# An attention pass over graph edges: the last of four message columns is weighed on ScalarE instead of VectorE

**Profiler page.** The page is one execution under the profiler, slowest core; times in us unless marked ns, Lnnn a source line. Parts: engine busy times, 40 slices in busy tenths (PEclk is TensorE's granted clock), DMA queues, the critical chain, the costliest instruction groups (busy, mean ns, idle before and its releaser), DMA issues. The chain is left out here.

```text
span 1951.4 us, 33614 instructions
## 1 busy us (share of the span) xinstructions
PE 1424.6 (73%) x9767; PEld 1115.2 (57%) x9767; DVE 1568.9 (80%) x3357; ACT 870.6 (45%) x1676; POOL 1068.6 (55%) x1168
## 2 busy tenths in 40 slices
PE   1301999737778778888778787777877777578988
PEld 0201333226666666666666666666666665248978
DVE  6546577766989999999999998999999998855454
ACT  0000788824444554455544444455554453212640
POOL 0530254567777777777777777777777770000000
PEclk9755555555989999999999899999999998888999
DMA  1211254456556555656655555655656562730000
GB/s 42 29 34 46 106 212 184 200 179 174 166 169 184 171 172 169 183 169 171 180 172 166 167 167 164 178 167 171 180 171 172 169 173 48 290 140 2 2 2 18
DMA packets 95186, 275.97 MB, mean 141 GB/s; under 512 B 33173, under 2 KB 37566, under 8 KB 90490
## 3 DMA queue, kind: packets, MB, share of 16 engines
q0 software_dynamic: 57504, 164.51, 31.8%
q1 hardware_dynamic: 37512, 109.31, 14.5%
HBM read 191.11 MB, written 83.89 MB: 141 GB/s over the span
## 5 line engine op out<-in xcount | busy, mean ns | idle before, releaser
L778 POOL DMA_INDIRECT att_ring<-message_table,l_msg_col x864 | 929.9, 1076 | 286.8 <-issue 257.8
L811 PE MATMUL att_part<-att_val,att_oh 128*128 128x265 f32 x1728 | 499.6, 437 | 188.3 <-ACT att_oh L923 135.8
L811 PEld LDWEIGHTS att_part<-att_val,att_oh 128*128 128x128 f32 x1728 | 345.1, 210 | 282.8 <-ACT att_oh L923 196.2
L876 ACT CAST att_windows<-att_cnt 128x500 f32 x405 | 232.2, 573 | 583.2 <-PE att_cnt L831 567.8
L996 DVE TENSOR_TENSOR att_val<-att_ring,att_ex 128x1056 f32<-128x1056 f32 x216 | 269.6, 1248 | 0.0
L801 PE MATMUL att_xd<-l_node,att_ohT 128*128 x1728 | 249.5, 290 | 24.9 <-issue 23.0
L801 PEld LDWEIGHTS att_xd<-l_node,att_ohT 128*128 128x128 f32 x1728 | 222.2, 201 | 33.9 <-issue 33.3
L988 DVE TENSOR_TENSOR g_sums<-g_sums,att_part 128x265 f32 x432 | 183.2, 424 | 47.1 <-PE att_part L811 37.2
L831 PE MATMUL att_cnt<-att_cell_h,att_lane_h 128*128 128x100 bf16 x1620 | 220.9, 268 | 0.0
L519 PE MATMUL msg_pm<-msg_w,l0t_xT 64*128 64x512 f32 x200 | 174.4, 1066 | 32.0 <-DMA msg_w<-in_L_gnn_rel_weight 23.2
L831 PEld LDWEIGHTS att_cnt<-att_cell_h,att_lane_h 128*128 128x128 bf16 x1620 | 145.1, 116 | 34.1 <-issue 9.6
(11 more groups left out here) (344 smaller groups left out, 2046.6 us busy)
## 6 DMA issues: line engine op xcount, KB each, us to landing
matrix<-att_windows SPq DMA_DIRECT2D x81, 525.0 KB
message_table<-msg_row SPq DMA_DIRECT2D x25, 1460.0 KB, 4.9
tail_matrix<-matrix SPq DMA_DIRECT2D x8, 1950.0 KB, 21.8
att_ring<-message_table,l_msg_col POOLq DMA_INDIRECT x864, 3.3
tail_matrix<-matrix SPq DMA_DIRECT2D x2, 1975.0 KB, 17.6
att_brk<-breaks SPq DMA_DIRECT2D x27, 64.5 KB
att_some<-some_break SPq DMA_DIRECT2D x54, 0.5 KB
l0t_x<-in_x SPq DMA_DIRECT2D x1, 768.0 KB
```

The source lines that it names most:

```text
L778: pool.indirect_dma_start(out=ring[:, t % RING, j, :], out_offset=None, in_=g.msg_dram[:, :], in_offset=bass.IndirectOffsetOnAxis(ap=g.msg ...
L811: m = pe.matmul(part[j][:, 0:OUTC], oh32[:, p % 2, 2 * j + h, :], val[:, p % 2, 2 * j + h, :], start=(h == 0), stop=(h == 1))
L876: act.copy(windows[:, bass.ds(at, BANKW)], cnt[r % 2][:, 0:BANKW]).then_inc(evacuated, 1)
```

**Timings so far.**

- median of 3 runs: 1947.83 us (1945.4 to 1949.38)
- profiled execution: 1953.22 us, its span 1951.4 us
- busy share of the span: TensorE, VectorE, ScalarE, GpSimd: 73%, 80%, 45%, 55%
- busy from 1200 to 1600 us (400 us): TensorE, VectorE, ScalarE, GpSimd: 317.45, 379.50, 201.39, 308.57 us
- granted TensorE clock, 400 to 800 and 1200 to 1600 us: 0.85 and 0.95 of full speed
- TensorE's `sums` waited for ScalarE's `oh32` (400 to 1650 us): 135.8 us, 121 times
- TensorE's `sums` waited for VectorE's add: 16.2 us, 24 times
- ScalarE's `empty_bank` waited for TensorE's counts: 567.8 us, 255 times
- GpSimd's gathers waited for "issue" / for VectorE's weighing: 257.8 us / 20.5 us

**Computes.**

```python
score = leaky_relu(jnp.einsum('ed,ehd->eh', diff_t, av))
m = jax.ops.segment_max(score, dst, num_segments=N)
ex = jnp.exp(score - m[dst])
...
w = alpha * lam
num = jax.ops.segment_sum(w[..., None] * msg_h, dst, num_segments=N)
den = jax.ops.segment_sum(w, dst, num_segments=N) + EPS
```

**Patch.** VectorE's `weigh` is cut to the first three columns of a step. A new function `weigh_last` on ScalarE does the fourth: four `activation` copies of 128 x 66 elements, one for each head, with `ex` as the scale of each partition. In ScalarE's turn it stands behind the first `empty_bank` (and the phase work) and ahead of `ohT` and `oh32`. A semaphore `last_ready` joins `val_ready` wherever that was waited for: in GpSimd's gather, in `sums`, and ahead of the writing of `ex`.

```diff
@@ gpsimd
                 if t >= RING:
                     pool.wait_ge(val_ready, t - RING + 1)
+                    pool.wait_ge(last_ready, t - RING + 1)
@@ tensor
             def sums(p):
                 pe.wait_ge(val_ready, p + 1)
+                pe.wait_ge(last_ready, p + 1)
@@ scalar
+            def weigh_last(p):
+
+                b, k = p // BS, p % BS
+                if k == 0:
+                    act.wait_ge(ex_ready, b + 1)
+                if p >= 2:
+                    act.wait_ge(part_ready, 2 * (p - 1))
+                act.wait_ge(landed[p % RING], 16 * S * (p // RING + 1))
+                c = k * S + S - 1
+                for h in range(H):
+                    at = MSG0 + h * HEAD
+                    ins = act.activation(val[:, p % 2, S - 1, h * HEAD:(h + 1) * HEAD], ring[:, p % RING, S - 1, at:at + HEAD], ACT.Copy,
+                                         scale=ex[:, b % 2, h, c:c + 1])
+                ins.then_inc(last_ready, 1)
+
...
                     if b >= 2:
                         act.wait_ge(val_ready, BS * (b - 1))
+                        act.wait_ge(last_ready, BS * (b - 1))
...
+                if 0 <= p < STEPS:
+                    weigh_last(p)
                 if u < STEPS:
                     act.wait_ge(turned_ready, u + 1)
@@ vector, weigh
-                dve.tensor_tensor(val[:, p % 2, :, 0:MSG].rearrange("p j (h c) -> p j h c", h=H),
-                                  ring[:, p % RING, :, MSG0:ROW].rearrange("p j (h c) -> p j h c", h=H),
-                                  ex[:, b % 2, :, k * S:(k + 1) * S].rearrange("p h c -> p c h").unsqueeze(3).to_broadcast([P, S, H, HEAD]),
+                n = S - 1
+                dve.tensor_tensor(val[:, p % 2, 0:n, 0:MSG].rearrange("p j (h c) -> p j h c", h=H),
+                                  ring[:, p % RING, 0:n, MSG0:ROW].rearrange("p j (h c) -> p j h c", h=H),
+                                  ex[:, b % 2, :, k * S:k * S + n].rearrange("p h c -> p c h").unsqueeze(3).to_broadcast([P, n, H, HEAD]),
                                   ALU.mult).then_inc(val_ready, 1)
```

More of the change, by code:

```diff
@@ L706, in attention @@
         (primed, static_loaded, oh_ready, turned_ready, ohT_ready, oh32_ready, xd_ready, qd_ready, products,
-         val_ready, part_ready, part_taken, hot_ready, counted, evacuated, flushed, block_loaded, block_done) = (
+         val_ready, last_ready, part_ready, part_taken, hot_ready, counted, evacuated, flushed, block_loaded, block_done) = (
             s.sem(n) for n in ("primed", "static_loaded", "oh_ready", "turned_ready", "ohT_ready", "oh32_ready", "xd_ready",
-                               "qd_ready", "products", "val_ready", "part_ready", "part_taken", "hot_ready",
+                               "qd_ready", "products", "val_ready", "last_ready", "part_ready", "part_taken", "hot_ready",
                                "counted", "evacuated", "flushed", "block_loaded", "block_done"))
```

**Predicted.** VectorE fullest, GpSimd's gathers nearly filling the pass, a TensorE-ScalarE loop without slack: 2.1 us less 1.2 us a block, 24 us over 27 blocks, trimmed to 10 us, gave 1958 us, between 1928 and 1995.

**Effect.** Change in run time: +5.2%.

The changed kernel takes 2047.91 us in the median (2042.17 to 2063.59, 4 runs) beside 1948.61 us for the kernel before: a ratio of 1.052 (95% interval 1.045 to 1.059), about 99 us slower. The forecast was 1958 us.

A forecast was written before the change was run, and what follows sets the result against it.

The forecast's parts named there:

- The direction and the round trip: TensorE and ScalarE's loop in the edge pass closes in 4.25 us without slack; kernel slower, chance 0.57.
- The price of the copies: Four ScalarE copies of 66 columns between empty_bank and oh32: about 0.21 us each, some 0.7 us a step.
- The three turns: Three steps of eight in the edge pass take the added 0.7 us in full, 2.1 us a block.
- The relief: VectorE's weighing falls 0.31 us a step, at most 67 us; about 1.2 us a block comes back.
- The sum: Whole edge pass: net 0.9 us a block, times 27 blocks 24 us; more like 10 us after start and drain.

**Why the prediction missed.**

**The cause.** The forecast was 1958 us, half a per cent slower; the kernel took 2047.91 us beside 1948.61 us, 5.2% slower. The change put 0.97 us of ScalarE's copies into every turn of a round trip between TensorE and ScalarE: the sums (one-hots times weighed messages), the counts behind them, ScalarE's emptying of the counts' bank, its two widening copies (the turned one-hots, then the one-hots of the next step), and the next sums, which wait for the second of those. With the same copies moved behind that second copy, out of the round trip, the kernel took 1949.29 us, the time of the kernel before (ratio 0.999, 0.997 to 1.002). With the copies left where the change has them but their results unused, and VectorE unrelieved, it took 2051.88 us (ratio 1.050, 1.045 to 1.055). So the place of the copies is the whole loss of 99 us, and neither ScalarE's added work (230 us), nor the added waits, nor the hand-over to TensorE and GpSimd.

**The direction and the round trip: right.** The prediction said that three turns of eight have no slack and would take the copies in full, and that TensorE's own work would cover the rest. Turn by turn that is what happened. In three turns of each block of eight the sums had started 0.05 to 0.14 us after the widened one-hots; those turns grew by 1.14, 0.87 and 1.59 us. In the other five they had started 0.73 to 1.29 us after; those turns changed by -0.33 to +0.20 us.

**The price of the copies: too low, 0.7 us for what measured 0.97 us.** The prediction took 0.21 us a copy, between a copy of 4 columns at 164 ns and an exponential of 128 columns at 251 ns. One of 66 columns lasts 340 ns, and four in a row hold back the next instruction by 0.96 to 0.98 us, 0.24 us each. Both of its models read PSUM and had a constant scale; these copies read SBUF and take their scale from a column of SBUF. The Trainium skill, in "ScalarE: Activation LUTs", section "What ACT_TABLE_LOAD costs", gives 186 ns + 0.833 ns per element with constant operands, 93 ns more for each operand that is a pointer, and an overlap of 93 ns between neighbours: an estimate of 334 ns for 66 elements, 0.24 us apart. The trace agrees. The trace of the kernel before had rows that price both differences (ScalarE by line, 400 to 1650 us):

```profile
L896 ACT ACTIVATE att_w_l<-att_w_t,g_one 128x32 f32<-128x32 f32 x27 | 8.7, 321 | 0.7 <-DVE att_w_t L1047 0.3
L897 ACT ACTIVATE att_w_l<-att_w_t,g_one 128x32 f32<-128x32 f32 x27 | 8.2, 306 | 0.0
...
L887 ACT ACTIVATE att_w_t<-att_w_m 128x32 f32<-128x32 f32 x27 | 6.2, 229 | 11.5 <-DVE att_w_m L1039 11.4
```

All three read 32 columns of SBUF. The two with a second operand in a column of SBUF (`g_one`) lasted 306 and 321 ns, the one without 229 ns: 77 to 92 ns for that operand. The prediction's two models, taken at 32 columns, give 184 ns, so reading SBUF is worth some 45 ns more. Its 0.21 us and these two make an estimate of 0.33 to 0.34 us, from rows that were there to read.

**The three turns: 3.6 us a block for 2.1 us.** At 0.97 us each they come to 2.9 us. The remaining 0.7 us lies for the most part in the turn whose sums follow the exponentials' table load (+1.59 us). There TensorE's idle time ahead of the sums grew from 0.85 to 1.82 us, and the sums themselves from 2.13 to 2.77 us: of 21 such sums 1 had taken over 3 us before the change, and 6 did after it. TensorE's granted clock in such sums stands below. No run isolates that part.

**The relief: 1.2 us a block forecast, nothing found.** This is the step that failed outright. The prediction let VectorE's relief give back 1.2 us a block (32 us over 27 blocks) where the sums had waited for an add or a one-hot; the waits of the sums for the add that the trace shows are 16.2 us, 0.6 us a block. The kernel with VectorE's relief, all the new waits and no copies at all took 1950.73 us (ratio 1.000, 0.998 to 1.002), and its TensorE stood idle ahead of the sums for 214.5 us, where it had been 188.3 us. Relieving VectorE by 178 us instead of 59 us (it weighed one column of four, in the kernel before) brought 0.4%. Two limits lay close to each other, and VectorE, busy 379.50 us of 400, was neither. One is the round trip: in these two relieved kernels the sums still waited for the widened one-hots (132.1 and 188.1 us), while GpSimd had 34.1 and 60.1 us to spare. The other is the gathers: with the round trip opened (the widening copy put first in ScalarE's turn of the kernel before) GpSimd waited for no ring slot at all, its gathers and the issue between them filled 1204 us end to end, and the time was 1944.93 us. A gain for VectorE leaves the round trip as it is; a loss in the round trip met nothing that softens it. What both together would bring, VectorE relieved and the round trip opened, no run shows.

**The sum.** Forecast: 2.1 us less 1.2 us a block, 24 us in all, trimmed to 10 us. Measured: 3.3 us a block, times 27 blocks 89 us, as much as the two profiled executions differ by. Of the 2.4 us a block between the forecast's 0.9 and the measured 3.3, 1.5 us is the copies' price and what comes with it, and 1.2 us the relief that isn't there, less 0.3 us that the five other turns gained; trimming 24 us to 10 us on the ground that the start and the drain of the pass are VectorE's had no row behind it.

**What to carry to other kernels.**

An engine that is busy 95% of a stage need not pace it: before work is moved off it, look for an engine whose back-to-back instructions and issue gaps already fill the stage (here GpSimd's 1188 of 1208 us), and for a round trip in which one engine starts within 0.1 us of the other's end. The Trainium skill, in "Perfetto Trace Analysis", section "Identifying the Most-Contended Engine", would start with the engine of the highest occupancy. Here that was VectorE, and taking 178 us off it gave 0.4%. Work that goes to a mostly idle engine has to stand where that engine waits for nobody's answer: ScalarE waited 567.8 us for TensorE's counts, and the same copies cost 99 us at one place of its turn and nothing 1.5 us further down. And a small instruction is priced by a row with the same memory and the same kind of operands, before its number of columns.

**What the runs showed of the hardware.**

**TensorE's granted clock.** From 1200 to 1600 us it was 0.95 of full speed before, with 317.45 us busy, and 0.91 after (the last three columns are the granted clock, the DMA share and GB/s):

```profile
1200.00:1600.00 400.00, 304.91 (x2022) 256.73 (x2022) 332.67 (x824) 242.52 (x680) 277.90 (x264) 0.91 0.55 158
```

In one turn of the changed kernel the sums had waited 3.07 us; in the 4.0 us that followed the granted clock was 0.50, the 1.2 GHz level, and they took 3.90 us where others take 2.06 us:

```profile
933.22 3.90 PE L813 MATMUL att_part<-att_val,att_oh 128*128 128x265 f32 x8 [3.07 <-ACT att_oh L943]
```

```profile
933.20:937.20 4.00, 3.98 (x12) 2.95 (x13) 3.75 (x8) 0.50 (x2) 3.09 (x4) 0.50 0.61 195
```

TensorE's busy time rose by 24 us in all (1424.6 to 1448.6 us). Yet sums of over 3 us are no more frequent after the change: 22 of the 168 middle ones, 28 before. They moved: from 1 to 6 in the turn without slack that follows the exponentials' table load, and from 6 to 1 in the next one, which had slack. How much of it lay on the path no run isolates; the 0.04 us a turn by which the way from the start of the sums to the emptying grew is 9 us.

**The gathers were shorter where VectorE weighed less.** With four columns weighed their mean was 1.076, 1.080 and 1.089 us (the kernel before, the copies added to it, its widening copy put first), with three 1.048, 1.054, 1.063 and 1.066 us, and with one 1.020 us. The copies added made a kernel as slow as the changed one, and its gathers took 1.080 us, so a slower pass alone doesn't shorten them; but among the kernels with three columns the two slower ones have the shorter gathers, and kernels with the same weighing differ by up to 0.018 us, each from one profiled execution. The Trainium skill, in "GPSIMD Engine Reference", section "1. Specifications", says that GpSimd's SBUF interfaces are shared with VectorE, with contention from VectorE instructions that have two SBUF inputs, as the weighing has. The order of the three groups agrees; no run measures a gather with VectorE quiet.
